# Storing the normalized rows once in token order and gathering them per expert, in an attention and mixture-of-experts kernel

### What is the reference?

```python
# x: (32, 100, 256), ctx: (32, 361, 256); 16 heads of 16; 16 experts, top 2, dff 1024
x = x + attention(layernorm(x), ctx, ctx)          # cross attention, softmax over 361 keys
x2d = layernorm(x).reshape(3200, 256)
logits = x2d @ router_w.T + router_b
vals, idx = top_k(logits, 2); gates = softmax(vals)
pos = place of each (token, choice) among the choices of its expert, in token order
kept = pos < 500                                   # capacity of an expert
gates = where(kept, gates / (sum of the token's kept gates + 1e-9), 0)
packed[expert, pos] = x2d[token]                   # rows that nobody fills are zero
h = gelu(packed @ w1[e] + b1[e]);  expert_out = h @ w2[e] + b2[e]
x = x + sum over the two choices of gate * expert_out[expert, pos]
```

### What was edited?

`packed` is gone. There is a small table `tag_table` with two floats a slot (gate, token number) and a table `token_rows` with the normalized tokens in token order behind one row of zeros. The zeroing is two transfers, issued ahead of phase A's loop: 64 KB of tags and one row. Each row of the batch stores its 100 normalized tokens once by a plain transfer on ScalarE's queue, in place of ScalarE's copy of them into a second half of the buffer; GpSimd still scatters twice per row of the batch, but two floats per token. In phase B an expert's table is loaded (twice: as index and as tags), GpSimd turns the token numbers into integers and gathers the 500 rows by four indirect transfers; an empty slot has number 0 and reads the row of zeros. The split of expert 0's weights moves from the end of phase A to the start of phase B, all of it on VectorE.

```diff
-    packed = nc.dram_tensor("packed", [SLOTS + EXPERTS * TOKENS, DX], F32, kind="Internal").ap()
+    tag_table = nc.dram_tensor("tag_table", [SLOTS + EXPERTS * TOKENS, 2], F32, kind="Internal").ap()
+    token_rows = nc.dram_tensor("token_rows", [1 + TOKENS, D], F32, kind="Internal").ap()
...
@@ phase A, gpsimd: gate
-                        st.after("xn2b", "gate")
                         st.after("gate", "gate")
...
                         for k in range(2):
-                            pool.wait_ge(s_zero, 16 * ZERO_DMAS)
+                            pool.wait_ge(s_zero, 32)
                             nc.gpsimd.indirect_dma_start(
-                                packed, bass.IndirectOffsetOnAxis(ap=scatter_row[b][:, k:k + 1].bitcast(U32), axis=0),
-                                xn2[b][:, k, :], None).then_inc(s_scatter[b], 16)
+                                tag_table, bass.IndirectOffsetOnAxis(ap=scatter_row[b][:, k:k + 1].bitcast(U32), axis=0),
+                                tag[b][:, k, :], None).then_inc(s_scatter[b], 16)
@@ phase A, gpsimd: output
                             pool.wait_ge(s_scatter[b], (n if st.i is None else st.i + n) * 32)
+                            pool.wait_ge(s_stored[b], (n if st.i is None else st.i + n) * 16)
...
-                    if st.i is None and st.base == SPLIT_AT:
-                        pool.wait_ge(T["w1h"], 1)
-                        nc.gpsimd.tensor_tensor(first_part(1), first_raw(0), first_part(0).bitcast(F32), ALU.subtract).then_inc(T["w1l"], 1)
@@ phase A, scalar
+                act.dma_start(tag_table[0:SLOTS, :].rearrange("(p r) c -> p (r c)", p=ZERO_PARTS), zeros[0:ZERO_PARTS, :]).then_inc(s_zero, 16)
+                act.dma_start(token_rows[0:1, :].rearrange("o (p n) -> (o p) n", p=2), zeros[0:2, :]).then_inc(s_zero, 16)
...
-                        nc.scalar.activation(xn2[b][:, 1, 0:D], xn2[b][:, 0, 0:D], ACT.Copy).then_inc(S["xn2b"], 1)
+                        act.dma_start(token_rows[bass.ds(st.row("route") * TOK + 1, TOK), :], xn2[b][:]).then_inc(s_stored[b], 16)
...
-                    if st.i is None and st.base < ZERO_STEPS:
-                        for c in range(st.base * ZERO_DMAS // ZERO_STEPS, (st.base + 1) * ZERO_DMAS // ZERO_STEPS):
-                            act.dma_start(empty[:, c], zeros[0:ZERO_PARTS, :].unsqueeze(1).to_broadcast([ZERO_PARTS, ZERO_REPEATS, ZERO_COLS])).then_inc(s_zero, 16)
@@ phase A, vector
-                    if st.i is None and st.base == SPLIT_AT:
-
-                        dve.wait_ge(S[f"score{CHUNKS - 1}"], BATCH)
-                        dve.wait_ge(s_w1_in[0], 32)
-                        nc.vector.tensor_copy(first_part(0), first_raw(0)).then_inc(T["w1h"], 1)
-                        dve.wait_ge(s_w2_in[0], 32)
-                        nc.vector.tensor_copy(first_part(2), first_raw(1)).then_inc(T["w2h"], 1)
@@ phase B, sync
-                def load_rows(x):
-                    if not x.there(0):
-                        return
-                    p, n = x.e % 2, x.value(x.e)
-                    x.after("rows_ps1", -2)
-                    src = packed[bass.ds(n * CAPACITY, CAPACITY), 0:D].rearrange("(t r) d -> r t d", r=ROWS)
-                    sp.dma_start(rows_in[p][:], src).then_inc(s_rows_in[p], 16)
+                def table_of(n):
+                    return tag_table[bass.ds(n * CAPACITY, CAPACITY), :].rearrange("(r t) d -> r t d", t=RT)
+
+                def load_index(x):
+                    if not x.there(1):
+                        return
+                    p, n = (x.e + 1) % 2, x.value(x.e + 1)
+                    x.after("index", -1)
+                    sp.dma_start(index_in[p][:], table_of(n)).then_inc(s_index_in[p], 16)
...
-                    src = packed[bass.ds(n * CAPACITY, CAPACITY), D:DX].rearrange("(t r) d -> r t d", r=ROWS)
-                    sp.dma_start(tags[p][:], src).then_inc(s_tags_in[p], 16)
+                    sp.dma_start(tags[p][:], table_of(n)).then_inc(s_tags_in[p], 16)
...
                     sp.wait_ge(s_scatter[b], 32 * batch_rows)
+                load_index(Expert(sp, -1, None, {}))
                 experts(sp, step)
@@ phase B, tensor: turn_rows
-                    x.after_dma(s_rows_in, 1, 16)
+                    x.after_dma(s_rows_in, 1, 16 * RT)
@@ phase B, vector, ahead of the experts
+                for layer, (arrived, high, low) in enumerate(((s_w1_in[0], "w1h", "w1l"), (s_w2_in[0], "w2h", "w2l"))):
+                    dve.wait_ge(arrived, 32)
+                    nc.vector.tensor_copy(first_part(2 * layer), first_raw(layer)).then_inc(T[high], 1)
+                    dve.wait_ge(T[high], 1)
+                    nc.vector.tensor_tensor(first_part(2 * layer + 1), first_raw(layer), first_part(2 * layer).bitcast(F32), ALU.subtract).then_inc(T[low], 1)
@@ phase B, gpsimd
+                def gather_rows(x):
+
+                    if not x.there(1):
+                        return
+                    p = (x.e + 1) % 2
+                    x.after("rows_ps1", -1)
+                    x.after_dma(s_index_in, 1, 16)
+                    nc.gpsimd.tensor_tensor(index_f[p][:], index_in[p][:, :, 1], no_shift[:], ALU.add).then_inc(T["index"], 1)
+                    pool.drain()
+                    nc.gpsimd.tensor_copy(index[p][:], index_f[p][:])
+                    pool.drain()
+                    for t in range(RT):
+                        nc.gpsimd.indirect_dma_start(rows_in[p][:, t, :], None, token_rows,
+                                                     bass.IndirectOffsetOnAxis(ap=index[p][:, t:t + 1].bitcast(U32), axis=0)).then_inc(s_rows_in[p], 16)
+
+                def step(x):
+                    gather_rows(x)
+                    add_rows(x)
+
+                nc.gpsimd.memset(no_shift[:], 0.0)
+                pool.drain()
+                for b in range(NB):
+                    pool.wait_ge(s_stored[b], 16 * len(range(b, BATCH, NB)))
+                gather_rows(Expert(pool, -1, None, {}))
                 nc.gpsimd.memset(rows_out[0][:], 0.0)
...
-                pool.wait_ge(T["w2h"], 1)
-                nc.gpsimd.tensor_tensor(w2_l[0][:], w2_raw[0][:], w2_h[0][:].bitcast(F32), ALU.subtract).then_inc(T["w2l"], 1)
...
-                experts(pool, add_rows)
+                experts(pool, step)
```

More of the change, by code:

```diff
@@ L58 @@
 ROWS = CAPACITY // RT
-DX = D + 2
 OUT_ROWS = 1 + TOKENS + CAPACITY
@@ L62 @@
 EPS_LN = 1e-5
-ZERO_DMAS, ZERO_REPEATS = 8, 4
-ZERO_COLS = SLOTS // ZERO_PARTS * DX // (ZERO_DMAS * ZERO_REPEATS)
+ZERO_COLS = SLOTS // ZERO_PARTS * 2
 NB = 3
@@ L176, in build @@
         rstd2 = pbufs("rstd2", [TOK, 2])
-        xn2 = pbufs("xn2", [TOK, 2, DX])
+        xn2 = pbufs("xn2", [TOK, D])
+        tag = pbufs("tag", [TOK, 2, 2])
         xn2_t = [pa("xn2_t", [P, KD, TOK])] * NB
@@ L211, in build @@
         s_zero = sem("zero_rows")
+        s_stored = sems("stored_", NB)
         s_x_in, s_ctx_in = sems("x_in_", NB), sems("ctx_in_", NB)
@@ L220, in build @@
             "mv2 xn2 pv_out d1_ps on d2_ps ont d3_ps x1 xn2t_ps xn2t lg_ps lg top8_at chosen "
-            "pf_ps places pos ge slot weight part total inverse gate xn2b max_ps max_t").split()}
+            "pf_ps places pos ge slot weight part total inverse gate max_ps max_t").split()}
         for t in range(KD):
@@ L287, in pipeline @@
                 step(Step(eng, s, None, {}))
-        SPLIT_AT = BATCH - 1 + LAG["attended"]
         N_CONST = 18 + NB
@@ L440, in _ @@
                 for b in range(NB):
-                    nc.gpsimd.tensor_scalar(xn2[b][:, :, D + 1:DX], tok_no_i[:].unsqueeze(2), float((b - NB) * TOK), None, ALU.add).then_inc(s_const, 1)
+                    nc.gpsimd.tensor_scalar(tag[b][:, :, 1:2], tok_no_i[:].unsqueeze(2), float((b - NB) * TOK), None, ALU.add).then_inc(s_const, 1)
                 nc.gpsimd.memset(minus_half[:], -0.5).then_inc(s_const, 1)
@@ L508, in step @@
                             pool.wait_ge(s_scatter[b], (n if st.i is None else st.i + n) * 32)
+                            pool.wait_ge(s_stored[b], (n if st.i is None else st.i + n) * 16)
                         row = x1[:, bass.ds(st.row("output"), 1), :].rearrange("p o d -> p (o d)")
-                        normalized(xn2[b][:, 0, 0:D], row, mv2[b], rstd2[b], "xn2")
+                        normalized(xn2[b][:], row, mv2[b], rstd2[b], "xn2")
                     if st.i is None and st.base < NB:
@@ L558, in values @@
                                              src[0:n, 0:D].rearrange("p (h d) -> p h d", h=HEADS), ACT.Copy).then_inc(S[f"v{kt}"], 1)
-                empty = packed[0:SLOTS, :].rearrange("(p r) d -> p (r d)", p=ZERO_PARTS).rearrange("p (c r n) -> p c r n", c=ZERO_DMAS, r=ZERO_REPEATS)
-                ZERO_STEPS = 6
+                act.dma_start(tag_table[0:SLOTS, :].rearrange("(p r) c -> p (r c)", p=ZERO_PARTS), zeros[0:ZERO_PARTS, :]).then_inc(s_zero, 16)
```

(22 more changed lines are left out.)

### What did one profiled run look like?

How to read it: one execution, slowest core, us unless ns; L and a number is a source line. 1 busy time by engine, 2 the same in 40 slices (tenths; PEclk the granted TensorE clock), 3 DMA queues, 4 the chain that set the end, 5 groups by cost and what they waited for, 6 DMA issues and landing times. The chain is left out here.

```text
span 1107.4 us, 24845 instructions
## 1 busy us (share of the span) xinstructions
PE 949.7 (86%) x8740; PEld 833.6 (75%) x8740; DVE 664.1 (60%) x1663; ACT 596.4 (54%) x1346; POOL 550.9 (50%) x641
## 2 busy tenths in 40 slices
PE   2535799999999999999997983499999999999993
PEld 1534688888878888887876772388988989899892
DVE  3223377777777777777774753066566565675651
ACT  1403466766767676676764651245555555555551
POOL 4622356666666666666663335303444334553345
PEclk9767889999999999999998985599999999999997
DMA  4465455656565565655654400425556545556433
GB/s 148 141 173 139 133 159 147 157 129 155 131 150 143 139 152 131 153 135 148 151 148 118 111 26 21 135 67 132 151 135 162 131 118 156 136 138 157 120 62 38
DMA packets 126286, 143.30 MB, mean 129 GB/s; under 512 B 45523, under 2 KB 103815, under 8 KB 126244
## 3 DMA queue, kind: packets, MB, share of 16 engines
q1 hardware_dynamic: 91036, 119.02, 40.0%
q0 software_dynamic: 31168, 15.48, 9.0%
q10 hardware_dynamic: 4040, 8.26, 2.1%
HBM read 60.24 MB, written 26.84 MB: 79 GB/s over the span
## 5 line engine op out<-in xcount | busy, mean ns | idle before, releaser
L649 DVE TENSOR_REDUCE neg_max<-peak_ps 100x1 f32<-100x362 f32 x512 | 262.4, 527 | 187.5 <-PE peak_ps L859 186.1
L536 ACT ACTIVATE probs<-score_ps 120x400 f32<-120x400 f32 (+1 forms) x384 | 194.0, 508 | 107.1 <-PE score_ps L839 103.2
L859 PE MATMUL peak_ps<-k_all,q_stack 96*100 96x362 f32 x512 | 187.8, 372 | 17.6 <-DMA k_all<-k_all 15.5
L839 PE MATMUL score_ps<-q_stack,k_all 128*120 128x200 f32 (+1 forms) x768 | 158.3, 289 | 34.3 <-DMA q_stack<-neg_max_t 33.1
L1242 ACT ACTIVATE hidden<-hid_ps,b_sb 128x500 f32<-128x500 f32 x128 | 86.6, 676 | 162.5 <-PE hid_ps L1181 145.0
L839 PEld LDWEIGHTS score_ps<-q_stack,k_all 128*120 128x120 f32 (+1 forms) x768 | 124.4, 189 | 57.9 <-issue 32.3
L1339 POOL DMA_INDIRECT out_x<-rows_out,token x64 | 144.0, 2249 | 29.0 <-issue 29.0
L1334 POOL TENSOR_TENSOR token_f<-spare,tags 125x4 f32<-125x4 f32 x16 | 10.5, 658 | 200.0 <-ACT rows_out L1232 195.6
L859 PEld LDWEIGHTS peak_ps<-k_all,q_stack 96*100 96x100 f32 x512 | 88.4, 174 | 25.1 <-DMA k_all<-k_all 16.3
L1301 DVE TENSOR_TENSOR hid_l<-hidden,hid_h 128x500 fp32r<-128x500 f32 x128 | 85.8, 671 | 34.3 <-ACT hid_h L1244 33.2
L1197 PE MATMUL out_ps<-k_all,hid_h 128*125 128x256 f32 x512 | 94.7, 283 | 3.0 <-DVE hid_l L1301 3.0
(11 more groups left out here) (145 smaller groups left out, 2155.0 us busy)
## 6 DMA issues: line engine op xcount, KB each, us to landing
x_all<-in_w SPq DMA_DIRECT2D x16, 1024.0 KB, 6.1
w_raw<-in_w SPq DMA_DIRECT2D x16, 1024.0 KB, 5.7
q_stack<-q_hl SPq DMA_DIRECT2D x256, 50.0 KB, 3.0
ctx_in<-in_ctx_t SPq DMA_DIRECT2D x32, 362.0 KB, 4.4
k_all<-k_h SPq DMA_DIRECT2D x128, 90.5 KB, 2.5
k_all<-k_l SPq DMA_DIRECT2D x128, 90.5 KB, 2.1
k_all<-k_all SPq DMA_DIRECT2D x64, 181.0 KB, 2.6
packed<-zeros ACTq DMA_DIRECT2D x8, 1007.8 KB
```

The lines of the kernel that those rows point to most:

```text
L536: nc.scalar.activation(probs[u % RING][0:n, :], score_ps[u % 2][0:n, 0:4 * TOK], ACT.Exp).then_inc(S[f"exp{u}"], 1)
L649: nc.vector.tensor_reduce(neg_max[b][:, h:h + 1], peak_bank(b, h + (h > 1))[0:TOK, 0:KEYS_EVEN], AXIS_X, ALU.max, negate=True).then_inc(S[ ...
L839: last = mm(score_ps[u % 2][0:n, at:at + 2 * TOK], k_stack[b][:, p, t, k0:k0 + n], q_stack[b][:, p, t, :, :].rearrange("p e t -> p (e t)") ...
L859: mm(peak_bank(b, h + (h > 1))[0:TOK, 0:KEYS_EVEN], q_stack[b][0:PART_ROWS, p, t, e, :], k_stack[b][0:PART_ROWS, p, t, :], start=True, sto ...
```

### How long did it take before?

| | |
|---|---|
| median of 3 runs | 1106.98 us (1106.44 to 1109.27) |
| the profiled execution's own time | 1109.16 us |
| its span in the trace | 1107.4 us |
| busy in the span: PE, VectorE, ScalarE, GpSimd | 949.7, 664.1, 596.4, 550.9 us |
| moved by DMA | 143.30 MB, mean 129 GB/s |
| of that by ScalarE's queue (the zeroing) | 8.26 MB |
| of that by GpSimd's indirect transfers | 15.48 MB |

### What was expected?

TensorE was taken to end the time in all three places. From 1107 us, -25 (filling of phase A), +3 (boundary) and +3 (GpSimd in phase B) gave 1088 us, 8 in 10 between 1070 and 1106.

### What happened to the run time?

Run time went up by 3.6%.

| | before | after |
|---|---|---|
| median of 4 runs | 1106.71 us | 1146.18 us |
| lowest to highest | 1102.55 to 1109.27 us | 1141.65 to 1151.4 us |
| span of the profiled execution | 1107.4 us | 1139.8 us |
| PE busy | 949.7 us | 955.1 us |
| GpSimd busy | 550.9 us | 638.1 us |

The kernel is slower by 3.6% (ratio 1.036, 95% interval 1.030 to 1.042). The profiled execution was the fastest of the changed kernel's four and the slowest of the kernel before's, so the two spans differ by only 32 of the 39 us.

A forecast was written before the change was run, and what follows sets the result against it.

The forecast's parts named there:

- just in time, perhaps a little late: Phase B: index 2.2 us, four gathers 6 and landing 3 fit the 11 us before the next turning of rows.
- all three places: Filling of phase A's pipeline, the boundary, and GpSimd in phase B; TensorE was said to end the time in each.
- filling of phase A: 50 to 150 us: zeroing shares the DMA engines with transfers feeding the score matmuls; removing it gains 25 us.
- boundary: Last scatter to first turning of rows: split leaving GpSimd's queue -2.5 us, index load and gathers about +6, net +3.
- GpSimd in phase B: Index preparation and gathers between the adds' end and the next turning of rows; +3 us over all experts.
- Preparing the index takes about 2.2 us: Phase B, GpSimd, after an expert's adds: the index's share of the 11 us before the next turning.
- A late gather was taken to cost half of its lateness: Phase B, in the slower case: gathers some 5 us late, half lost by each of 14 experts, 35 us.
- strongest way to the other side: Phase B: gathers cost as much as adds (2.3 us), 35 us lost, start gains only 20: about 1122 us; slower overall 0.11.
- its two bounds, 36 and 42 us: Phase A, 50 to 150 us: 5.43 MB of zeroing at 152 GB/s is 36 us; TensorE's idle time is 42.

### Why the prediction failed: a drain behind indirect transfers

The forecast was 1088 us, faster by 1.7%. The time was 1146.2 us, slower by 3.6%.

**The main cause of the outcome.** GpSimd's `drain` didn't end before the indirect transfers ahead of it had landed: in three kernels' traces 46 such drains, behind adds and gathers alike, all ended 0.2 to 0.35 us after the last landing. The change puts the gathers' index conversion, a small operation, a drain and a cast, right behind the previous expert's adds, and the adds' own conversion often right behind the gathers. Behind 700 us such a drain took 3.9 to 6.2 us in the changed kernel, against 0.5 us before the change. The same long drain appeared in the kernel before the change when one was put right behind its adds (5.7 us on average), where it cost no time. With the changed kernel's conversion moved ahead of the adds, so that no drain stands between adds and gathers, and all 128 indirect transfers of phase B kept in their order, the time was 1064.7 us. With one drain put back between adds and gathers it was 1152.5 us.

**The step that failed.** The prediction gave 11 us from the end of one expert's adds to the next turning of rows, and filled them with 2.2 us for preparing the index, 6 us for four gathers and 3 us for their landing: "just in time, perhaps a little late". That there is almost nothing to spare was right. With the conversion moved ahead of the adds, the last gather landed 0.8 to 1.9 us before the turning in twelve cases of thirteen. What failed is the price of the index behind the adds, 2.2 us, into which no wait for the adds' landing went.

**What bounds the kernel where the change acts.** The prediction named TensorE in all three places. In the filling of phase A, TensorE's waits for transfers are the loss (41 of 42 idle us). At the boundary TensorE only waits (19.2 us before, 25.5 us after), and the loads, gathers and landings set the time. In phase B TensorE isn't what ends the time after the change: it waits for gathered rows, which wait for GpSimd. That is the second thing that the prediction had wrong there. Two experts took GpSimd 57.8 us (from 747.87 to 805.65 us), of which 15.1 us were three long drains and 2.0 us a wait for ScalarE. Take both out, leave 0.5 us for each drain, and two experts need 42 us, below the 46.8 us that TensorE took before the change. That is what the kernel with the moved conversion shows: 23.3 us per expert, and about 4 us of GpSimd waiting for ScalarE in each.

**GpSimd in phase B, forecast +3 us, measured +75 us.** Three parts of this term:
- "Preparing the index takes about 2.2 us" is near what the tokens' conversion ahead of the adds took in the kernel before (2.5 us, from 844.30 us to the first add at 846.82), where no transfer was in flight and the drain took 0.5 us. Behind the adds, the same steps took 8.2 us for one expert of the changed kernel (from 774.44 us to the first gather at 782.63), 5.1 of them the first drain. A small operation's cost was carried to a place where it isn't small.
- Four gathers at 1.3 us, 6 us with their gaps, and 3 us of landing: measured a median of 1.3 us each, 7.0 us with their gaps for that expert, and a median of 4.6 us of landing. This part was some 3 us short, and by itself it makes nothing late: with the moved conversion TensorE waited for gathered rows for 0.2 us in all after 700 us.
- A late gather was taken to cost half of its lateness. But with its drains long, GpSimd has almost no free time left, and all that an expert takes beyond TensorE's 23.4 us is paid for: 5.8 us per expert, over 13 experts. Seen from TensorE, the phase's extra time is some 61 us of waits for gathered rows behind the boundary and 19.5 us of longer matmuls (397.0 instead of 377.5 us for the same 2432) at a lower granted clock (0.89 on average against 0.97), which came with waits of up to 8 us.

The prediction's strongest way to the other side, gathers 5 us late for each expert and 1122 us in all, had the right place and nearly the right lateness (5.8 us per expert), but another reason: gathers as slow as the adds. They weren't (medians of 1.3 against 2.0 us). That it came nearer to the measured time than the forecast did is luck.

**The filling of phase A, forecast -25 us, measured -46 us.** The mechanism was right: the zeroing held back the transfers that feed the score matmuls. TensorE's waits for two of them, between 50 and 150 us, fell from 40.7 to 11.2 us, and were 43.6 us with the zeroing put back. With the eight 1 MB transfers put back into the changed kernel the time rose by 50 us, and the last turning of peaks in phase A moved from 605.2 to 651.4 us, where it was before the change (651.6). The size was off. The prediction stayed far below its two bounds, 36 and 42 us, for idle time that belongs to the filling itself. But only 13 of those 100 us stayed idle after the change. And neither figure was a bound: both look at 50 to 150 us alone, which saw 5.43 of the zeroing's 8.26 MB (at 152 GB/s all of it would be 54 us), and the granted clock there was 0.74 beside TensorE's waits, against 0.93 afterwards. How much each of the two gave was not separated.

**The boundary, forecast +3 us, measured about +1 us, with 2.4 us behind it.** The last scatter came 7.6 us sooner after the last turning of peaks than before (forecast 2.5); 4.5 us are the length of GpSimd's weight split, which stood ahead of it, and where the rest comes from was not tested (with the old zeroing put back it was 4.7 us sooner). From the last scatter to the first turning the index load and gathers take 8.8 us more than one plain load (forecast 6). The next 2.4 us lie between the first and the third turning. There the second expert's gathers start only at 672.8 us: they stand behind GpSimd's wait of 7.0 us for the zero rows of the output, which isn't on the chain that ended last in the kernel before.

**The sum.** In the profiled executions: -46.4 - 7.6 + 8.8 + 2.4 + 75.2 = +32.4 us, from 1107.4 to 1139.8 us. Without the 75 us the change is a gain of some 43 us, and the kernel with the moved conversion had 41 of it: 1064.7 against 1105.4 us.

What stays open: how the gain in phase A divides between the bytes that are gone and the higher clock, and where 3 of the 7.6 us ahead of the last scatter come from.

### What carries over to other kernels?

Before work is added behind an engine's indirect transfers, look at what it does first: if it synchronizes, price it by the landing of those transfers (here medians of 4.6 us after their issue for gathers and 5.9 to 6.8 us for adds, and up to 9.5 us for the last add of an expert), not by the length of its instructions elsewhere. Prepare indices for the next round together with this round's, ahead of all transfers, so that the synchronization comes where nothing is in flight. And when an engine off the critical path gets a new task, add up its whole round, waits included, against the time of one round of the engine that bounds the kernel; its free time in the old profile (11 us per expert here) is only an answer if the new task costs there what it cost elsewhere. Follow the result to its landing as well: in the kernel with the moved conversion GpSimd was free for 4 us per expert, but the rows landed only about 1 us before they were needed.

### What did the runs show of the hardware?

- A drain on GpSimd took 0.2 to 0.8 us with no indirect transfer in flight, and 2.7 to 8.2 us right behind four of them, adds or gathers. It ended 0.2 to 0.35 us after the last one's landing (46 drains in three kernels). A small operation ahead of the drain isn't held: it started 0.8 us before the last add's instruction ended (747.87 against 748.63 us).
- An indirect transfer of 125 rows of 1 KB held GpSimd for 1.2 us at least (median 1.3) as a gather and for 2.0 us at least (median 2.0) as an add. Scattering 100 entries took 1.03 us each with 1032 bytes and 1.03 us with 8.
- Eight background transfers of 1 MB cost 50 us of time while the pipeline filled, though the engines' busy share between 50 and 150 us was 0.51 and 0.55 with them and 0.58 without.
